# Two window-attention layers on eight cores: the maxima of the softmax added by a further matmul, the convolution matrix loaded whole, the residual as a matmul, and a new order of all engines between the attentions

**Profile.** How to read it: one execution, slowest core, us unless ns; L and a number is a source line. 1 busy time by engine, 2 the same in 40 slices (tenths; PEclk the granted TensorE clock), 3 DMA queues, 4 the chain that set the end, 5 groups by cost and what they waited for, 6 DMA issues and landing times.

```text
span 130.4 us, 2400 instructions; the slowest of 8 cores (128.3 to 130.4 us)
## 1 busy us (share of the span) xinstructions
PE 112.1 (86%) x920; PEld 85.7 (66%) x920; DVE 78.0 (60%) x192; ACT 57.3 (44%) x97; POOL 35.9 (28%) x38
## 2 busy tenths in 40 slices
PE   6998999908899989955959999999976789999960
PEld 2563469906777768634457979897765567788740
DVE  5956237508376994545962276799266786972251
ACT  0609484410558785511013051665221878755620
POOL 8960098000001913017920000600006410210110
PEclk9995999997579999999599999999999999999998
DMA  3980016666683000000000000037565300000011
GB/s 98 201 212 26 0 59 176 183 198 185 184 193 87 5 0 5 3 0 0 0 0 0 5 0 0 0 59 206 167 207 169 98 0 8 0 5 0 0 45 47
DMA packets 7022, 9.22 MB, mean 71 GB/s; under 512 B 903, under 2 KB 6265, under 8 KB 7012
## 3 DMA queue, kind: packets, MB, share of 16 engines
q1 hardware_dynamic: 7012, 9.08, 25.8%
HBM read 2.98 MB, written 0.30 MB: 25 GB/s over the span
## 4 chain that ended last, share of the span: by engine, by line
PE 48%; DVE 15%; issue 11%; SPq 10%; ACT 6%; DMA 4%; POOL 2%; DVEq 0%
SPq L377 10%; PE bank_b L457 6%; PE bank_a L502 5%; PE bank_b L535 4%; PE bank_b L686 4%; PE bank_a L561 4%; PE bank_a L665 4%; PE bank_c L553 4%; PE bank_b L526 4%; ACT probs L1079 3%; PE bank_a L457 3%; PE bank_b L490 3%; PE bank_a L584 3%; ACT q_aug L1057 3%; DVE neg_max L849 2%
## 5 line engine op out<-in xcount | busy, mean ns | idle before, releaser
L842 DVE TENSOR_REDUCE neg_max<-bank_a 98x2 f32<-98x392 f32 x40 | 21.0, 559 | 7.5 <-PE bank_a L502 7.2
L1079 ACT ACTIVATE probs<-bank_b 98x784 f32<-98x784 f32 x24 | 19.1, 822 | 11.0 <-PE bank_b L535 10.9
L535 PE MATMUL bank_b<-q_aug,k_aug 128*98 128x196 f32 x96 | 14.1, 273 | 1.6 <-ACT q_aug L1057 1.6
L502 PE MATMUL bank_a<-k_aug,q_aug 128*98 128x196 f32 x80 | 14.9, 289 | 0.3
L457 PE MATMUL bank_b<-idle 128*128 128x512 bf16 (+1 forms) x47 | 13.3, 416 | 1.9 <-DVE idle L967 1.2
L1215 POOL TENSOR_TENSOR attn<-attn,sums 128x196 f32<-128x196 f32 x11 | 6.6, 602 | 28.9 <-DVE sums L867 28.9
L1219 POOL COPY conv_w<-conv_rows 126x1568 f32<-126x1568 f32 x3 | 9.2, 3125 | 19.4 <-DMA conv_rows<-in_conv_block 19.4
L1057 ACT ACTIVATE q_aug<-bank_b 4x784 fp32r<-4x784 f32 x12 | 9.7, 806 | 10.4 <-PE bank_b L526 10.2
L502 PEld LDWEIGHTS bank_a<-k_aug,q_aug 128*98 128x98 f32 x80 | 10.6, 179 | 4.3 <-DVE neg_max L842 2.6
L535 PEld LDWEIGHTS bank_b<-q_aug,k_aug 128*98 128x98 f32 x96 | 11.4, 174 | 2.3 <-ACT q_aug L1057 2.3
L553 PE MATMUL bank_c<-probs,v_aug 128*32 128x196 f32 x192 | 11.3, 334 | 0.0
(11 more groups left out here) (116 smaller groups left out, 194.3 us busy)
## 6 DMA issues: line engine op xcount, KB each, us to landing
q_aug<-rel SPq DMA_DIRECT2D x16, 128.6 KB
q_aug<-high SPq DMA_DIRECT2D x8, 147.0 KB
k_aug<-high SPq DMA_DIRECT2D x8, 147.0 KB
conv_rows<-in_conv_block SPq DMA_DIRECT2D x7, 110.2 KB
q_aug<-low SPq DMA_DIRECT2D x4, 147.0 KB
k_aug<-low SPq DMA_DIRECT2D x4, 147.0 KB
w_o<-in_w_o SPq DMA_DIRECT2D x2, 288.0 KB
w_qkv<-in_w_qkv SPq DMA_DIRECT2D x1, 432.0 KB
```

Of the source, the lines that this page charges most:

```text
L502: ins = mm(tile_a(use)[0:HALF, z * T:(z + 1) * T], q_aug[:, n // 2, i, n % 2, z * HALF:(z + 1) * HALF], k_aug[:, n // 2, i, n % 2, :], sta ...
L535: ins = mm(tile_b(use)[0:HALF, m, z * T:(z + 1) * T], k_aug[:, p, i, m, z * HALF:(z + 1) * HALF], q_aug[:, p, i, m, :], start=True, stop=True)
L842: v.tensor_reduce(neg_max[:, i, n // 4, :, n % 4], tile_a(use)[0:HALF, 0:2 * T].rearrange("p (z t) -> p z t", z=2), AX_X, ALU.max, negate= ...
L1079: s.activation(probs[0:HALF, pair % PROBS].rearrange("p m z t -> p m (z t)"), tile_b(use)[0:HALF, :, 0:2 * T], ACT.Exp).then_inc(b_done_of ...
```

**Old kernel.**

| what | before |
|---|---|
| time, median of 2 runs | 133.31 us (132.83 to 133.78) |
| profiled execution: its own time / its span | 132.26 us / 130.4 us |
| spans of the 8 cores | 128.3 to 130.4 us |
| granted clock of the cores, share of full | 0.929 to 0.969 |
| busy PE / DVE / ACT / POOL | 112.1 / 78.0 / 57.3 / 35.9 us |
| chain that ended last, by engine | PE 48%, DVE 15%, issue 11%, SPq 10%, ACT 6%, DMA 4%, POOL 2% |
| the DMA issues of `q_aug` and `k_aug` (L377) in that chain | 10% |

**Computes.**

```
x = x + L0(gn(x))            # x: 16 x 14 x 14 x 192; gn: group norm, 32 groups
x = x + L1(gn(x))
L0, L1: 12 heads of 16 channels over 196 tokens
  qkv = x @ w.T + b          # L0: plus low-rank parts of q and v
  L1: q, k, v = layer_norm(depthwise conv 3x3(q, k, v))
  attn = scale*q @ k.T + rel_h + rel_w      # 196 x 196 for each head
  out  = softmax(attn) @ v   # L1: + q
  return out @ w_proj.T + b_proj
```

**Modification.** In both attentions the first heads no longer have a product of their own, and maxima are neither transposed nor copied to `q_aug`. `scoresT` leaves its sum open, and `add_max` adds, for each head, two more matmuls whose stationary operand is the column of negated maxima repeated 98 times and whose moving operand is the identity, twice. The order becomes one of pairs of heads.

In layer 0 the sum of the output projection begins with x times an identity (its last row the bias), statistics are taken from that sum in PSUM, and ScalarE copies it to `xT`. `conv_w` comes by three DMAs of 0.79 MB instead of seven of 110 KB and a rearrangement on GpSimd. The first two projections of image 0 come ahead, the q channels of layer 1 go from VectorE to ScalarE, and between the attentions the orders, the fill-in matmuls (`WARM`) and the order of the moves into `q_aug` and `k_aug` differ.

```diff
-        ("mean", 1): 3, ("var", 1): 1, ("xn", 1): 2, ("conv", 0): 4, ("conv", 1): 4, ("conv", 2): 5, ("ln", 0): 1, ("ln", 1): 4, ("rel", 1, 0): 1, ("rel", 1, 1): 0,
+        ("mean", 1): 0, ("var", 1): 4, ("mean", 2): 0, ("var", 2): 0, ("xn", 1): 0, ("conv", 0): 0, ("conv", 1): 0, ("conv", 2): 5, ("ln", 0): 1, ("ln", 1): 0, ("rel", 1, 0): 5, ("rel", 1, 1): 0,
...
+    steps = [("scores", 0, 0), ("scores", 0, 1), ("scoresT", 0, 0)]
+    for n in range(G * PAIRS):
+        i, p = divmod(n, PAIRS)
+        for m in range(2):
+            if n < G * PAIRS - 1:
+                steps += [("scores", *divmod(2 * n + 2 + m, NH))]
+            steps += [("bias", i, 2 * p + m)]
+        if n < G * PAIRS - 1:
+            steps += [("scoresT", *divmod(n + 1, PAIRS))]
+        else:
...
+                steps += [("sum", 0, 0), ("project", 0, 0)]
+        if n >= 2 and n % 2 == 0:
+            steps += [("values", *divmod(n // 2 - 1, QUADS))]
+    steps += [("values", 1, 2)]
+    if layer == 0:
+        steps += [("project", 0, 1), ("project", 0, 2), ("sum", 1, 0), ("project", 1, 0), ("project", 1, 1), ("mean", 0, 0), ("project", 1, 2),
+                  ("var", 0, 0), ("mean", 1, 0), ("var", 1, 0), ("early", 0, 0), ("early", 0, 1)]
...
+            def add_max(layer, i, n):
+                p, m = divmod(n, 2)
+                use = ("scoresT", layer, i, p)
+                a_wait_done(pe, ("scores", layer, i, n))
                 for z in range(2):
+                    dst = tile_b(use)[0:HALF, m, 0:2 * T].rearrange("p (k t) -> p k t", k=2)
+                    ins = mm(dst[:, :, z * HALF:(z + 1) * HALF],
+                             neg_max[:, i, n, z:z + 1].to_broadcast([HALF, HALF]),
+                             ident_r[:].unsqueeze(1).to_broadcast([HALF, 2, HALF]), start=False, stop=(z == 1),
+                             skip_group_check=True)
+                if m:
+                    ins.then_inc(b_full_of(use), 1)
...
+                for c in range(2):
+                    mm(sum_tile(i, c), ident_b_o0[:, c, :], x_rows[:, i, c, :], start=True, stop=False)
...
+            for t in range(3):
+                rows = slice(t * HD, (t + 1) * HD)
+                sp.dma_start(conv_w[:, rows], a["conv_w"][:, rows]).then_inc(conv_w_loaded[t], 16)
...
-            sp.dma_start(q_aug[0:2 * FP].bitcast(F32).rearrange("r l i c t -> r (l i c) t"),
-                         key_rows[0:2 * FP, 0:T].unsqueeze(1).to_broadcast([2 * FP, HC * IC, T])).then_inc(max_cleared, 16)
-            for i in range(G):
-                load_q_high(1, i)
-                load_q_low(1, i)
-            for axis in range(2):
-                load_rel(1, axis, 0)
+            load_q_high(1, 0)
+            load_q_low(1, 0)
+            load_rel(1, 0, 0)
             load_k_high(1, 0)
             load_k_low(1, 0)
-            for axis in range(2):
-                load_rel(1, axis, 1)
+            load_rel(1, 1, 0)
+            load_q_high(1, 1)
+            load_q_low(1, 1)
+            load_rel(1, 0, 1)
             load_k_high(1, 1)
             load_k_low(1, 1)
+            load_rel(1, 1, 1)
...
             attention(0)
 
-            group_norm_mean(1, 1, 1)
             output_bias()
-            group_norm_var(1, 1, 1)
-            tokens_qkv(0, 0)
             tokens_qkv(0, 1)
+            tokens_qkv(1, 1)
             convolve(0)
-            tokens_qkv(1, 0)
-            tokens_qkv(1, 1)
             convolve(1)
+            tokens_qkv(2, 0)
+            tokens_qkv(2, 1)
             channels(0)
-            tokens_qkv(2, 0)
             relative(1, 0)
+            channels(1)
             relative(1, 1)
-            channels(1)
-            tokens_qkv(2, 1)
             convolve(2)
...
+                for n in range(G * PAIRS):
+                    maxima(layer, *divmod(n, PAIRS))
+                    if n >= 4 and n % 2 == 0:
+                        normalise(layer, *divmod(n // 2 - 2, QUADS))
+                normalise(layer, 1, 1)
+                normalise(layer, 1, 2)
...
             channel_sums(0)
             centre(0)
+            channel_sums(1)
             variance(0)
+            centre(1)
             scale(0)
-            channel_sums(1)
-            channels_q()
-            centre(1)
             variance(1)
+            scale(1)
             relative(1, 0)
-            scale(1)
+            channels_k()
             relative(1, 1)
-            channels_k()
```

More of the change, by code:

```diff
@@ L57 @@
 MOVES = 10
+SPREADS = 4
 QUADS = NH // 4
@@ L90, in attention_steps @@
[L90 to L109, removed]
+    steps = [("scores", 0, 0), ("scores", 0, 1), ("scoresT", 0, 0)]
[8 more added lines that the diff above has]
+        else:
+            if layer:
+                steps += [("residual", 0, 0), ("residual", 0, 1)]
+                steps += [("project", 0, q) for q in range(QUADS)]
+            else:
+                steps += [("sum", 0, 0), ("project", 0, 0)]
+        if n >= 2 and n % 2 == 0:
+            steps += [("values", *divmod(n // 2 - 1, QUADS))]
@@ L112, in attention_uses_a @@
+    steps += [("values", 1, 2)]
+    if layer == 0:
+        steps += [("project", 0, 1), ("project", 0, 2), ("sum", 1, 0), ("project", 1, 0), ("project", 1, 1), ("mean", 0, 0), ("project", 1, 2),
+                  ("var", 0, 0), ("mean", 1, 0), ("var", 1, 0), ("early", 0, 0), ("early", 0, 1)]
+    else:
+        steps += [("project", 1, q) for q in range(QUADS)]
+    return steps
 def attention_uses_a(layer):
@@ L116, in attention_uses_a @@
             uses += [("scores", layer, i, n)]
-        elif product == "residual" or (layer == 0 and product == "project" and n == 0):
+        elif product == "residual" or (product == "sum" and i == 0):
             uses += [("proj", layer, i, half) for half in ((n,) if layer else range(2))]
@@ L124 @@
 USES_A += [("v", i) for i in range(G)] + attention_uses_a(0)
-USES_A += [("qkv", t, i) for t in range(2) for i in range(G)]
+USES_A += [("qkv", t, 1) for t in range(2)]
 USES_A += [("ln", t, i) for t in range(2) for i in range(G)]
@@ L130, in attention_uses_b @@
 def attention_uses_b(layer):
-    return [(product, layer, i, n) for product, i, n in attention_steps(layer) if product in ("first", "max", "scoresT")
+    return [(product, layer, i, n) for product, i, n in attention_steps(layer) if product == "scoresT"
             ] + [("proj", layer, 1, z) for z in range(2) if layer]
@@ L172, in build @@
         w_qkv1 = sb("w_qkv1", [CK + 1, 2, 3 * C])
-        w_o = [sb(f"w_o{n}", [128, QUADS, C]) for n in range(2)]
+        w_o0_all = sb("w_o0_all", [128, QUADS * C + 2 * CK])
+        w_o = [w_o0_all[:, 0:QUADS * C].rearrange("p (q c) -> p q c", q=QUADS), sb("w_o1", [128, QUADS, C])]
+        ident_b_o0 = w_o0_all[0:CK + 1, QUADS * C:].rearrange("p (c m) -> p c m", c=2)
         w_oq = sb("w_oq", [CK + 1, 2, C])
         rel_w = sb("rel_w", [CK, 4, NF, HC])
-        conv_rows = sb("conv_rows", [HALO, HALF, TR])
         conv_w = sb("conv_w", [HALO, TR, HALF])
@@ L306, in b_done_of, with sum_tile, sum_wait_full @@
             return b_done[TILE_B[use]]
+        def sum_tile(i, c):
+            return bank_b[0][0:CK, c, 0:T] if i else tile_a(("proj", 0, 0, c))[0:CK, 0:T]
+        def sum_wait_full(eng, i, c):
+            if i:
+                eng.wait_ge(sum1_full, c + 1)
+            else:
+                a_wait_full(eng, ("proj", 0, 0, c))
         def y_tile(i, z):
@@ L529, in scores_t @@
[L529 to L537, removed]
+                        mm(tile_b(use)[0:HALF, m, z * T:(z + 1) * T], k_aug[:, p, i, m, z * HALF:(z + 1) * HALF],
+                           q_aug[:, p, i, m, :], start=(z == 0), stop=False, skip_group_check=True)
@@ L574, in values0, with add_input @@
                 ins.then_inc(a_full_of(use), 1)
+            def add_input(i):
+                if i == 0:
+                    pe.wait_ge(out_w_loaded, 16 * len(out_w_loads))
+                    for c in range(2):
+                        a_wait_free(pe, ("proj", 0, 0, c))
+                else:
+                    b_wait_done(pe, ("scoresT", 0, G - 1, PAIRS - 2))
+                for c in range(2):
+                    mm(sum_tile(i, c), ident_b_o0[:, c, :], x_rows[:, i, c, :], start=True, stop=False)
             def project0(i, q):
-                if (i, q) == (0, 0):
-                    pe.wait_ge(out_w_loaded, 16 * len(out_w_loads))
                 pe.wait_ge(attn_ready, quad_of(0, i, q) + 1)
                 for c in range(2):
[L581 to L585, removed]
+                    ins = mm(sum_tile(i, c), w_o[0][:, q, c * CK:(c + 1) * CK], attn[:, i, q, 0:T],
+                             start=False, stop=(q == QUADS - 1))
                     if q == QUADS - 1:
-                        ins.then_inc(a_full_of(use), 1)
+                        ins.then_inc(sum1_full if i else a_full_of(("proj", 0, 0, c)), 1)
             def project_residual(i, z):
@@ L641, in attention @@
```

(144 more changed lines are left out.)

134 lines of the change are left out of this document (47 added, 87 removed).

**Outcome.** New time over old: 0.9388, so faster.

The changed kernel takes 125.44 us (median of 11 runs) against 133.21 us (10 runs): a ratio of 0.9388, 95% interval 0.9338 to 0.9437, so 6.1% faster. The medians are of all runs and the ratio is of the fast ones, for in some runs of either kernel some cores show a lower granted clock and take longer. The span of the profiled execution is 121.8 us; over the cores it is 119.6 to 121.8 us. The time lies inside the range, 5.4 us above the forecast of 120.0.

A forecast was written before the change was run, and what follows sets the result against it. Prediction: no one engine's work bound the kernel before, TensorE stood behind chains; after, VectorE paces the attentions. 133.3 - 4.5 - 4.5 - 5 = 119.3, put at 120.0 us for bubbles; range 114.5 to 127 us.

The forecast's parts named there:

- Attention 0, 4.5 us less: In attention 0, from 29.2 to 60.6 us before: 4.5 us off, as copy and matmuls that transpose go.
- six chains, one for every four heads: In each attention: TensorE stands behind maxima, transposition, 0.81 us ScalarE copy, transposed product, exponential; the copy goes six times.
- 20.1 us was put down for VectorE: In an attention: 24 maxima of 0.56 us are 13.4, six normalisations of some 1.1 us each 6.7.
- VectorE then sets the pace: In both attentions after the change: VectorE's maxima, 13.4 us, and normalisations, 6.7 us, bound the time.
- had put down 0.7 us: In the total: bubbles between TensorE and VectorE, tied head by head, raise 119.3 to 120.0 us.
- Attention 1, 4.5 us less: In attention 1, from 98.2 to 130.4 us before: the same 4.5 us off as attention 0.
- The attention's part is near 25 to 27 us: In each attention: VectorE's work plus about 5 us of start, last exponential, values, projection and small gaps.
- The stage between, 5 us less: Between the attentions, 60.6 to 98.2 us before: about 5 us off by the residual pass, fill-in matmuls and moves.
- The last move of image 0: Into `k_aug`, landing at 97.95 us before: about 5 us earlier in its stage, four issues of some 0.6 us fewer ahead.
- q waits for the second convolution: Between the attentions: a cost named against the gain there, beside ScalarE's copy of four sums; no size of its own.
- The larger convolution load is off the path: During attention 0: the 2.4 MB load has all of that attention and is off the path.
- The rival, a clock at half in the attentions: In an attention: TensorE waits at each head, clock halves, matmuls double, kernel ends at 137 us; slower had 0.06.

**Why the time fell by 6%, and what the prediction had right and wrong.**

The prediction said 120.0 us, with 4.5 us off each of the two attentions and 5 off the stage between them. Measured were 125.44 us, and 4.5, 0.9 and 3.3 us. The direction held, and the time fell inside the range.

**Main cause.** The gain is the new way of the maxima. The kernel before with the new attentions alone took 125.22 us beside 132.93 (0.944), and the whole change 125.44 beside 133.21 (0.939). The maxima no longer travel over a transposition, a 0.81 us copy on ScalarE and the transposed product before the first exponential. This shortens the way from the first scores to the first product with values from 10.6 to 6.2 us in attention 0 and from 9.5 to 6.6 in attention 1. It is not all: with the new attentions alone, 3.2 us came off the stage between them, as the rows for the maxima need no clearing (1.4 us) and as VectorE's group norm met less of a copy on GpSimd (up to 1.8 us, not separated from a new place of the residual).

**Attention 0, 4.5 us less: the size right, the reason only in part.** 31.7 fell to 27.2 us. The prediction had the saving spread over six chains, one for every four heads, and came to 25 to 27 us by VectorE's work. The runs show one entry of 6.2 us and a pace for four heads that is no better than before, 3.27 us against 3.0 to 3.2. Behind the first wait the chain of each group had been hidden under other work already. That the sum came out is in part luck: 20.1 us was put down for VectorE, where six groups of TensorE's 3.26 us make 19.6.

**"VectorE then sets the pace": wrong.** With each maximum taken over half of the columns, 0.35 us in place of 0.55, the kernel took 125.08 us, and four heads still 3.24 us. In the changed kernel four heads take 3.27 us, all of it TensorE in the chain, while VectorE stands idle for 0.28 us of them and has 2.98 us of work, 17.9 us in an attention and not 20. The prediction counted the added matmuls and then left TensorE's sum out. With one of the two added matmuls of each head gone, four heads took 3.17 us and not the 2.9 that TensorE's work alone would give, so the two engines also wait for each other, for which the prediction had put down 0.7 us.

**Attention 1, 4.5 us less: the step that failed.** It came to 0.9 us (32.6 to 31.8). "The attention's part is near 25 to 27 us" was written once for both attentions, but attention 1 has more on TensorE. Between its last two products with values TensorE's timeline in the changed kernel has the residual of image 0 and that image's projection:

```profile
109.65 0.88 PE L563 MATMUL bank_c<-probs,v_aug 128*32 128x196 f32 x16
...
112.94 2.12 PE L631 MATMUL bank_a<-w_o,attn 128*98 128x192 f32 x12
114.98 0.88 PE L563 MATMUL bank_c<-probs,v_aug 128*32 128x196 f32 x16
```

These two lie 5.3 us apart, where the same two in attention 0 lie 2.7 us apart (48.58 and 51.30 us). Before, such matmuls lay between the heads, where TensorE waited for maxima; now TensorE has no such time, and the stretch behind the first values product grew from 23.1 to 25.2 us. That another place for them would win some back was not tried. The other part is at the start: the first exponential waited for the root of v's variance until 94.1 us, although the first maxima had been added by 92.9. With that variance left out, the entry took 5.3 us in place of 6.6 and attention 1 30.5 in place of 31.8, though the kernel's own time, 125.44 us again, did not show it.

**The stage between, 5 us less: 3.3, and for other reasons than those named.** The 0.76 us residual pass did go, but moving it to TensorE with all the reordering was worth nothing by the stages: with the new attentions and the whole load of the convolution matrix alone, the stage took 33.3 us, against 34.0 with everything. The last move of image 0 was to come 5 us earlier in its stage. It came no earlier: its issue ended 28.5 us behind the first projection of layer 1 before and after (medians of the eight cores). With three moves of image 1 no longer ahead the queue itself did get shorter, 8.4 us from the first move of q to the last issue of the image in place of 11.5. But it started 20.1 us behind that projection in place of 17.0, on every core. The queue's first and last moves for image 0, before and then after, whose first projections began at 67.22 and 59.86 us:

```profile
84.17 3.53 SPq L377 DMA_DIRECT2D q_aug<-high  x2
...
95.12 0.58 SPq L377 DMA_DIRECT2D k_aug<-low  x1
```

```profile
79.93 1.22 SPq L390 DMA_DIRECT2D q_aug<-high  x2
...
86.62 1.72 SPq L390 DMA_DIRECT2D q_aug<-rel  x2
```

The prediction named a cause of this against itself, "q waits for the second convolution", and gave it no size: the later start cost the 3.1 us that the shorter queue won. In these two traces q's own convolution already begins 6.5 us behind the first projection in place of 3.9, as k's projections and the output bias stand ahead of it now. What did pay was one thing that the prediction named (no clearing of rows; with the new attentions alone this stretch took 29.6 us in place of 31.0) and one that it called off the path.

**"The larger convolution load is off the path": true of the load, and it missed the copy that went.** In the kernel before, GpSimd's rearranging copy ran beside group norm on VectorE, and one pass of 0.37 us took 3.81 (3.70 to 3.81 us over the eight cores). With the matrix loaded whole and nothing else changed, every pass took 0.37 us and the kernel 131.26 us beside 132.93 (0.989). The stretch from the last projection of attention 0 to the first of layer 1 lost only 1.5 us of the 3.4, as TensorE's own order had been hidden behind the long pass. The sign was in the chain of waits, as an "issue" of 3.05 us between the starts of two such passes. The Trainium skill, SBUF — State Buffer, section "Who interferes with whom", says that VectorE in its two-port modes, which `tensor_scalar` can enter, and GpSimd lock a shared pair of ports for a whole instruction, and that the loser is blocked fully. The trace is in keeping with a full block: the pass ended within half a microsecond of GpSimd's second copy, and so did one that began later and took 1.62 us. That the pass was in a two-port mode no run here shows.

**The rival, a clock at half in the attentions: did not come.** The granted clock was full, 2.4 GHz, from 36 to 48 us and from 98 to 108 us in the changed kernel. In the first 8 us of attention 0 (28 to 36 us) it was 0.79 of full, between its two levels, and there it had been 0.67 before. TensorE had waited 2.9 us for the moves just ahead of its first scores.

The new attentions alone save 5.6%, the matrix alone 1.1%, both 6.5% (interval 5.7 to 7.4), everything 6.1% (5.6 to 6.6). In the stretch from the last projection of attention 0 to the first of layer 1 the two gains overlap: 1.8 and 1.5 us alone, 2.5 together.

**What to carry to other kernels.**

When a value has to get back into a matmul's result, adding it in PSUM by one more matmul can be cheaper than sending it through another engine, even where the extra matmuls make the steady pace no better: here the gain was in the latency of the first groups. A shorter queue of moves helps only if it does not start later. Price each attention (or layer) by its own list of work, not once for both: matmuls that filled waits become path when the waits go. And when one VectorE pass is many times longer than its siblings, look at what GpSimd runs beside it before asking what the pass does.

**What the runs showed of the hardware.**

A column of 98 maxima, repeated 98 times by an access pattern as the stationary operand, loads like any other: 172 ns mean against 171 for the scores' operand, and the matmul that uses it takes 266 ns against 278. Two such matmuls take 0.18 to 0.19 us in the stream at full clock.

A reduction over half of the columns took 0.35 us and over all 0.55, so, if the rest grows with the columns, some 0.15 us of each is there at any length, an estimate: (2 x 0.35) - 0.55.

VectorE's `tensor_scalar` (0.37 us alone), beside a pair of GpSimd copies of 3 us each, lost 3.4 us when it began 2.3 us into the pair, and 1.25 us when it began 4.5 us into it (with the new attentions alone): it ended with the second copy both times, and did not come in between the two.
